# Moving the output transposes of six chunks from TensorE to VectorE in a two-layer recurrent kernel

### Which function is being tuned?

```python
f, i = sigmoid(x @ W_f.T + b_f), sigmoid(x @ W_i.T + b_i)
f, i = f / (f + i + 1e-8), i / (f + i + 1e-8)
u = i * (x @ W_h.T + b_h)
L = cumsum(log(f + 1e-8), axis=1)                  # over the 64 steps
scale = exp(L[:, -1:] - concat([0, L], 1)[:, :-1])
x1 = x + cumsum(scale * u, axis=1) + exp(L) * cond[:, None]
h = cond
for t in range(64):                                # the serial part
    h = tanh(x1[:, t] @ Wx + b + h @ Wh)
    out[:, t] = x1[:, t] + h
```

### Which lines change?

VectorE transposes the summed chunk in 32x32 blocks straight from `den` into `o_rows`, for chunks 0 to 5; eight DMAs of 128-byte runs put the blocks of a chunk where they belong. Chunk 6 goes the old way, and chunk 7 keeps its own path. ScalarE's PSUM copies of chunks 0 to 5 go, and so do TensorE's waits for them. The order of VectorE's list, of ScalarE's early list and of the tables is another throughout.

```diff
+        def out_block(c, q, h):
+            rows = out[h * 32:(h + 1) * 32, c * T:(c + 1) * T, :]
+            return rows.rearrange("b t (a q r) -> q b (t a) r", a=HALVES, q=4)[q]
...
         SPLIT_AFTER = [{},
                        {3: ((2, 0),), 4: ((2, 1),)},
-                       {1: ((3, 0),), 2: ((3, 1),), 7: ((4, 0),)},
-                       {0: ((4, 1),), 6: ((5, 0),), 7: ((5, 1),)},
-                       {6: ((6, 0), (6, 1))},
-                       {4: ((7, 0),)},
+                       {1: ((3, 0), (3, 1))},
+                       {0: ((4, 0),), 1: ((4, 1),), 7: ((5, 0), (5, 1))},
+                       {6: ((6, 0),), 7: ((6, 1),)},
+                       {7: ((7, 0),)},
                        {0: ((7, 1),)},
...
         TRANSPOSES = [{},
-                      {3: 1, 7: 2, 11: 1, 15: 4},
...
-                      {3: 1, 7: 3, 15: 3, 19: 1}]
+                      {},
...
+                      {7: 1, 15: 3, 19: 1, 23: 3}]
-        PIECES = [{27: 6, 31: 2},
...
-                  {1: 1, 3: 1, 7: 2, 9: 1, 15: 2, 20: 1, 23: 5, 26: 4, 27: 2, 30: 2, 31: 3},
-                  {7: 4, 9: 3, 12: 1, 15: 1, 19: 1, 23: 3, 27: 2, 28: 3, 29: 2, 31: 4},
+        PIECES = [{27: 1, 29: 4, 31: 3},
...
+                  {3: 2, 7: 4, 11: 2, 15: 4, 19: 2, 23: 4, 27: 2, 30: 1, 31: 3},
+                  {7: 3, 11: 2, 15: 4, 19: 3, 23: 4, 27: 4, 31: 4},
...
-            for c in range(NCH - 1):
-                sp.wait_ge(o_rows_ready, 2 * c + 2)
-                for j in range(2):
-                    sp.dma_start(pair_rows(c, j), ...)
+            for c in range(NCH - 2):
+                sp.wait_ge(o_rows_ready, c + 1)
+                for h in range(2):
+                    for q in range(4):
+                        rows = o_rows[q * 32:(q + 1) * 32, c % 2, h * T * B:(h + 1) * T * B]
+                        sp.dma_start(out_block(c, q, h), rows.rearrange("b (n r) -> b n r", r=32))\
+                            .then_inc(o_stored[c % 2], 16)
...
-            nc.scalar.preload_act_table_set("sigmoid_and_others")
             split_x(0)
...
             sigmoids(0)
+            split_x(2)
             inverses((0,))
-            split_x(2)
...
                 if c >= RING:
-                    dve.wait_ge(o_in_psum, T // 2 * (c - RING + 1))
+                    dve.wait_ge(o_rows_ready, c - RING + 1)
...
+            def transpose_out(c):
+                for th in range(2):
+                    dve.wait_ge(o_sum[c % 2][th], 16 * (c // 2 + 1))
+                ...
+                if c >= 2:
+                    dve.wait_ge(o_stored[c % 2], 128 * (c // 2))
+                rows = o_rows[:, c % 2, :].rearrange("p (h t a r) -> p t h (a r)", h=2, t=T, a=HALVES)
+                nc.vector.transpose(rows, den[:, c % RING].rearrange("p a (m s) -> p m a s", s=32))\
+                    .then_inc(o_rows_ready, 1)
```

More of the change, by code:

```diff
@@ L111, in build @@
         o_in_psum = sem("o_in_psum")
+        o_late_rows_ready = sem("o_late_rows_ready")
+        o_first_rows_ready = sem("o_first_rows_ready")
         o_rows_ready = sem("o_rows_ready")
@@ L173, in build @@
         OUT_AFTER = [{},
[L174 to L180, removed]
+                     {},
+                     {},
+                     {},
+                     {},
+                     {},
+                     {},
+                     {3: ((6, 0),), 5: ((6, 1),)}]
         STEP_ORDER = (((0, 0), (1, 0), (0, 1), (1, 1)), ((0, 0), (0, 1), (1, 0), (1, 1)))
         TRANSPOSES = [{},
[7 rows of a table removed]
-        PIECES = [{27: 6, 31: 2},
[6 rows of a table removed]
+                      {},
+                      {},
+                      {},
+                      {},
+                      {},
+                      {},
+                      {7: 1, 15: 3, 19: 1, 23: 3}]
+        PIECES = [{27: 1, 29: 4, 31: 3},
[6 rows of a table added]
                   {}]
@@ L225, in _ @@
                 load_x(n)
-            for c in range(NCH - 1):
-                sp.wait_ge(o_rows_ready, 2 * c + 2)
-                for j in range(2):
[L229 to L233, removed]
+            for c in range(NCH - 2):
[5 more added lines that the diff above has]
+                            .then_inc(o_stored[c % 2], 16)
+            sp.wait_ge(o_late_rows_ready, 2)
+            for j in range(2):
+                sp.dma_start(pair_rows(NCH - 2, j),
+                             o_rows[j * B:(j + 1) * B, (NCH - 2) % 2, :].rearrange("b (k d) -> b k d", d=D))\
+                    .then_inc(o_stored[(NCH - 2) % 2], 16)
             for k, part in ((1, slice(0, 3 * D)), (2, slice(3 * D, 4 * D))):
+                if k == 1:
+                    sp.wait_ge(o_first_rows_ready, 1)
                 sp.wait_ge(o_last_rows_ready, k)
@@ L238, in _ @@
                                  o_rows[j * B:(j + 1) * B, (NCH - 1) % 2, part]).then_inc(o_stored[1], 16)
-            sp.wait_ge(o_stored[0], 32 * (NCH // 2))
-            sp.wait_ge(o_stored[1], 32 * (NCH // 2 + 1))
+            sp.wait_ge(o_stored[0], 128 * (NCH // 2 - 1) + 32)
+            sp.wait_ge(o_stored[1], 128 * (NCH // 2 - 1) + 64)
         @block.gpsimd
@@ L339, in out_rows @@
             def out_rows(c, part):
[L340 to L344, removed]
+                act.wait_ge(o_in_psum, 2 * part + 2)
+                if part == 0:
+                    act.wait_ge(o_stored[c % 2], 128 * (c // 2))
                 nc.scalar.activation(o_rows[:, c % 2, 2 * part * D:2 * (part + 1) * D],
-                                     ps[:, 4 * (c % 2) + part], ACT.Copy).then_inc(o_rows_ready, 1)
+                                     ps[:, 4 * (c % 2) + part], ACT.Copy).then_inc(o_late_rows_ready, 1)
             def move_candidate(c):
@@ L381, in _ @@
             layer1_weight()
+            first_state()
             split_x(5)
-            first_state()
             sigmoids(4)
@@ L387, in _ @@
             sigmoids(5)
+            split_x(7)
             move_candidate(7)
-            split_x(7)
             sigmoids(6)
@@ L392, in _ @@
             move_candidate(6)
+            nc.scalar.preload_act_table_set("sigmoid_and_others")
             sigmoids(7)
@@ L408, in _ @@
             act.wait_ge(o_last_in_psum, 2)
-            act.wait_ge(o_stored[(NCH - 1) % 2], 32 * ((NCH - 1) // 2))
+            act.wait_ge(o_stored[(NCH - 1) % 2], 128 * ((NCH - 1) // 2))
             nc.scalar.activation(o_rows[:, (NCH - 1) % 2, 0:2 * D].rearrange("p (k d) -> p k d", k=2),
                                  ps[:, 4 * (NCH % 2) + 2].rearrange("p (k d) -> p k d", k=2), ACT.Copy)\
-                .then_inc(o_rows_ready, 1)
+                .then_inc(o_first_rows_ready, 1)
         @block.vector
@@ L571, in first_layer @@
                                             q_s[:, c, :, half_cols(th)], ALU.add).then_inc(x1_ready, 1)
+            def transpose_out(c):
+                for th in range(2):
+                    dve.wait_ge(o_sum[c % 2][th], 16 * (c // 2 + 1))
+                if c < 2 and moved_out(f"rows {c}"):
+                    dve.wait_ge(w_moved_ready, moved_out(f"rows {c}"))
+                if c >= 2:
[3 more added lines that the diff above has]
+                    .then_inc(o_rows_ready, 1)
             def x1_rest(c, th):
@@ L583, in bias_to_psum @@
                 dve.wait_ge(h_ready, HALVES * T * (c - 1))
-                if bank < 2:
-                    dve.wait_ge(o_rows_ready, 2 * (c - 2) + bank + 1)
                 nc.vector.tensor_copy(ps[:, 4 * (c % 2) + bank:4 * (c % 2) + bank + n, 0:T // 2 * B],
@@ L628, in _ @@
             chunk_split(2)
+            ratio(0)
             i_by_den(0)
-            ratio(0)
-            denominator(1)
             suffix(0, 7)
+            chunk_split(3)
             suffix(0, 6)
             suffix(0, 5)
-            chunk_split(3)
             suffix(0, 4)
             suffix(0, 3)
+            suffix(0, 2)
+            denominator(1)
             denominator(2)
-            suffix(0, 2)
             suffix(0, 1)
@@ L651, in _ @@
             suffix(1, 2)
-            i_by_den(1)
             suffix(1, 1)
             suffix(1, 0)
+            suffix(2, 7)
             weight_split(2)
+            i_by_den(1)
             chunk_split(5)
[L657 to L662, removed]
             suffix(2, 6)
@@ L667, in _ @@
             suffix(2, 2)
+            denominator(3)
+            denominator(4)
+            chunk_split(6)
             suffix(2, 1)
+            i_by_den(2)
+            suffix(2, 0)
+            layer1_weight_rest()
             ratio(3)
-            ratio(4)
-            suffix(2, 0)
             by_suffix(1)
@@ L675, in _ @@
             suffix(3, 5)
+            i_by_den(3)
             suffix(3, 4)
-            i_by_den(3)
             suffix(3, 3)
@@ L680, in _ @@
             suffix(3, 1)
-            chunk_split(7)
+            ratio(4)
             suffix(3, 0)
             suffix(4, 7)
+            suffix(4, 6)
+            suffix(4, 5)
```

(174 more changed lines are left out.)

### What does the profiler show before the change?

The page is one execution under the profiler, slowest core; times in us unless marked ns, Lnnn a source line. Parts: engine busy times, 40 slices in busy tenths (PEclk is TensorE's granted clock), DMA queues, the critical chain, the costliest instruction groups (busy, mean ns, idle before and its releaser), DMA issues.

```text
span 186.0 us, 3101 instructions
## 1 busy us (share of the span) xinstructions
PE 174.2 (94%) x1155; PEld 156.2 (84%) x1155; DVE 134.5 (72%) x291; ACT 120.1 (65%) x244; POOL 24.4 (13%) x28
## 2 busy tenths in 40 slices
PE   6599999799999999998999999999999999999790
PEld 6478788678888888887899999999999999999680
DVE  0045396799999999999999999999999591400041
ACT  5319997999998998755431574756655656463350
POOL 1000000000200103231022012220222211222000
PEclk9999999999999999999999999999999999999999
DMA  4996351240230144999140347174651736625444
GB/s 104 234 247 167 100 125 36 77 115 0 55 63 0 34 78 85 184 183 197 31 62 0 56 74 155 20 150 60 121 108 19 154 56 107 122 37 133 59 112 113
DMA packets 12910, 17.83 MB, mean 96 GB/s; under 512 B 2080, under 2 KB 10720, under 8 KB 12896
## 3 DMA queue, kind: packets, MB, share of 16 engines
q0 software_dynamic: 4960, 7.87, 25.6%
q1 hardware_dynamic: 6848, 9.77, 21.0%
q10 hardware_dynamic: 1088, 0.00, 0.3%
HBM read 5.57 MB, written 4.19 MB: 53 GB/s over the span
## 4 chain that ended last, share of the span: by engine, by line
PE 32%; issue 30%; DVE 12%; ACT 8%; POOL 7%; DMA 6%; SPq 1%; POOLq 0%; DVEq 0%
PE ps L1086 8%; POOL den L261 7%; PE ps L944 6%; PE ps L950 5%; PE ps L946 5%; PE ps L1065 4%; DMA h_t<-in_L_cond_W_i 3%; DMA den<-h_t 3%; DVE suf L472 3%; PE ps L935 3%; ACT den L304 2%; ACT q_s L296 1%; ACT L301 1%; DVE q_s L454 1%; DVE den L433 1%
## 5 line engine op out<-in xcount | busy, mean ns | idle before, releaser
L1086 PE MATMUL ps<-h_t,wh_f 128*128 128x128 f32 x504 | 72.5, 282 | 0.4 <-ACT h_t L332 0.4
L1086 PEld LDWEIGHTS ps<-h_t,wh_f 128*128 128x128 f32 x504 | 63.8, 191 | 3.1 <-ACT h_t L332 1.3
L332 ACT ACTIVATE h_t<-ps,bias 128x64 f32<-128x64 f32 x112 | 32.8, 314 | 37.9 <-PE ps L1086 34.4
L944 PE MATMUL ps<-x_hi,wt_lo 128*128 128x512 f32 x96 | 38.2, 398 | 0.0
L946 PE MATMUL ps<-x_hi,wt_hi 128*128 128x512 f32 x96 | 37.5, 390 | 0.0
L950 PE MATMUL ps<-x_lo,wt_hi 128*128 128x512 f32 x96 | 29.7, 391 | 0.0
L261 POOL DMA_DIRECT2D den<-h_t x14 | 16.7, 1195 | 69.2 <-ACT h_t L332 69.2
L944 PEld LDWEIGHTS ps<-x_hi,wt_lo 128*128 128x128 f32 x96 | 18.1, 188 | 4.1 <-issue 0.6
L950 PEld LDWEIGHTS ps<-x_lo,wt_hi 128*128 128x128 f32 x96 | 18.0, 188 | 4.0 <-DVE x_lo L419 0.3
L946 PEld LDWEIGHTS ps<-x_hi,wt_hi 128*128 128x128 f32 x96 | 18.1, 188 | 3.4
L540 DVE SCALAR_TENSOR_TENSOR r_d<-r_d 128x128 f32<-128x128 f32 x64 | 18.2, 285 | 0.4
(11 more groups left out here) (70 smaller groups left out, 233.4 us busy)
## 6 DMA issues: line engine op xcount, KB each, us to landing
x_rows<-in_x SPq DMA_DIRECT2D x16, 256.0 KB, 4.1
x_lo<-x_hi POOLq DMA_DIRECT2D x8, 512.0 KB, 5.2
den<-h_t POOLq DMA_DIRECT2D x14, 256.0 KB, 3.8
out_x<-x_rows SPq DMA_DIRECT2D x14, 256.0 KB, 3.3
out_x<-x_rows SPq DMA_DIRECT2D x2, 192.0 KB, 2.7
h_t<-in_L_cond_W_f SPq DMA_DIRECT2D x1, 256.0 KB, 5.4
h_t<-in_L_cond_W_i SPq DMA_DIRECT2D x1, 256.0 KB, 6.4
h_t<-in_L_cond_W_h SPq DMA_DIRECT2D x1, 256.0 KB, 7.7
```

The costliest lines, as they stand in the source:

```text
L332: nc.scalar.activation(h, z, ACT.Tanh, bias=bias[:, 3, a:a + 1]).then_inc(h_ready, 1)
L944: last = nc.tensor.matmul(to, w_lo[:, dk, rows], x_hi[:, c, dk], start=dk == 0, stop=False, skip_group_check=True)
L1086: return nc.tensor.matmul(bank[:, :, cols(t // 2)], wh_f[:, dk, a * P:(a + 1) * P], twice, start=False, stop=dk == 1, skip_group_check=True)
```

### What were the times without the change?

| | |
|---|---|
| time, median of 3 | 187.86 us (187.05 to 189.97) |
| the profiled execution | 187.82 us; span 186.0 us |
| granted TensorE clock, mean | 0.999 |
| PE busy | 174.2 us (94%), 1155 matmuls |
| DVE busy | 134.5 us (72%) |
| ACT busy | 120.1 us (65%) |
| DMA written to HBM | 4.19 MB |

### What was expected?

The prediction took TensorE as gapless from 86 us, with VectorE setting the pace into chunk 6; gains of 0.9 us there and 1.0 us in chunk 7, less small stalls, made about 2 us: 186.0 us, range 182.5 to 191.0.

### Did it help?

Change in run time: -2.8%.

The changed kernel takes 182.39 us (182.11 to 182.68), beside 188.11 us before; the ratio is 0.972 (95% interval 0.969 to 0.974). One of the four runs of the kernel before, 189.97 us, was a slow one; without it that median is 187.86 us, and the gain is 5.5 us.

What follows compares the result with a forecast made beforehand.

Steps and rivals of the forecast that it cites:

- TensorE: 48 transposes at 0.11 us, 5.3 us at the most: On gapless TensorE, 48 of 56 output transposes go; four cost 0.44 us, so 5.3 us is the most this gives.
- One VectorE transpose like any 128x1024 pass, 1.22 us: On VectorE, each moved output transpose was priced like other 128x1024 passes, 1.22 us; six are 7.3 us.
- No gain up to chunk 4: Two transposes ahead of chunk 5's first-layer sum (+2.4), three decay steps behind it (-0.9): done at 135.5 us, no gain until there.
- VectorE needs 11.4 us per chunk from then on and sets the pace into chunk 6: After chunk 5's sum, VectorE's steps, passes, rests, product and transpose total some 11.4 us per chunk, setting the pace into chunk 6.
- the sixteen small prefix and decay steps: Part of VectorE's work per chunk after chunk 5's first-layer sum: sixteen small steps, priced at 5.1 us.
- the forecast's 0.9 us of gain in these chunks: VectorE sets the pace into chunk 6, and only there some 0.9 us come back.
- the forecast's best case: VectorE wins its time back early and the kernel takes 183 us.
- About 1 us in chunk 7 from the later slots: In chunk 7 TensorE stood 1.4 us for the late accumulation; transposes one step later save about 1 us.
- ScalarE's twelve copies are off the path: ScalarE loses twelve evictions of 0.59 us each, taken to be off the path.
- The way to slower, 192.5 us: Transposes cost twice as much, or 128-byte runs delay accumulating DMAs; ScalarE waits in order for chunk 7's sum: 192.5 us.
- 1.25 us of lead: Before chunk 4's steps want chunk 5 as filling, the lead is 1.6 us, of which the two splits take 1.25.
- 4,096 runs of 128 bytes per chunk might hold up the accumulating DMAs: Part of the way to slower: 4,096 runs of 128 bytes per chunk delay the accumulating DMAs, 5.34 us before.

### Why was the prediction wrong?

The forecast was 186.0 us, 182.5 to 191.0, and the kernel takes 182.39 us. The direction was right, the gain (about 2 us) was less than half of the 5.5 us measured.

The main cause of the measured gain: in chunks 4 to 6 of the recurrence TensorE has no gap (between 136 and 166 us no matmul waits, before or after), the move of the output transposes to VectorE takes work off it there, and the new places of ScalarE's splits and of TensorE's projection pieces let the recurrence run on while VectorE is busier. Those three chunks take 31.1 us instead of 34.7. Neither half does it alone. With the new order alone the kernel took 187.94 us, with the move alone 191.23 us, and with both 182.39 us, against 187.6 to 187.9 us for the kernel before.

- **TensorE: 48 transposes at 0.11 us, 5.3 us at the most.** Their price was right where TensorE is the bound: 24 stand-in transposes put back into chunks 4 to 6 lengthened those chunks by 2.3 us, 0.097 us each, and the kernel by 1.9 us. Put back into chunks 1 to 3 they cost 0.6 us. As a ceiling the 5.3 us did not hold in kind: all 48 put back, together with ScalarE's copies but without any wait, gave only 2.9 us back, and with the order equal the whole move is worth 5.6 us. The other 2.7 us, by difference, are put down to the waits of TensorE on the old way out in this order, for the accumulating DMA and for ScalarE's copy of a bank, of which that kernel's trace shows 2.4 us. The kernel before, in its own order, shows one such wait, 1.4 us in chunk 7; what makes up the 1.3 us of the 3.6 that the 24 stand-ins leave over was not isolated.
- **One VectorE transpose like any 128x1024 pass, 1.22 us.** It takes 1.238 us. The Trainium skill, in "Vector Engine (DVE) Microarchitecture Reference", section "The reshape front-end and per-opcode configuration", says that the 32x32 array in front of the lanes sustains one element per cycle and lane in a transpose; the trace agrees in that a transpose takes as long as an addition of the same size, 1,238 ns beside 1,220 ns.
- **No gain up to chunk 4.** Right: chunk 3 ends at 135.35 us instead of 135.57. Chunk 5's first-layer sum, the VectorE pass that completes the chunk's x1, was forecast for 135.5 us and done at 134.9. That VectorE holds up these chunks, as the forecast has it, is not shown; that 24 stand-ins cost only 0.6 us there fits it.
- **VectorE needs 11.4 us per chunk from then on and sets the pace into chunk 6.** This is the step that failed. From chunk 5's first-layer sum to chunk 6's VectorE took 9.2 us, and TensorE ran its chunks in 10.4 us without waiting. The term that was mis-sized is the sixteen small prefix and decay steps: 5.1 us by 0.32 us each, the rate of a run of one chain; in the new list the two chains take turns and a step starts every 0.20 us, 3.3 us for sixteen. That rate stood in the timeline of the kernel before as well:

```profile
120.00 0.28 DVE L532 TENSOR_TENSOR q_s<-q_s 128x128 f32<-128x128 f32 x1
120.20 0.28 DVE L540 SCALAR_TENSOR_TENSOR r_d<-r_d 128x128 f32<-128x128 f32 x1
120.41 0.28 DVE L532 TENSOR_TENSOR q_s<-q_s 128x128 f32<-128x128 f32 x1
```

The long passes likewise start the next one after 1.14 us, not 1.22. So chunk 6's sum was done at 144.1 us, where the forecast's rate gives 146.9, and the forecast's 0.9 us of gain in these chunks was 3.6 us. This is near the forecast's best case, in which VectorE wins its time back early and the kernel takes 183 us. No run changed VectorE's order and nothing else. The nearest are two runs with the move and the old split and piece tables: with the new lists, and the later slots in chunk 7, chunk 6's sum is done at 144.3 us instead of 147.3, and the kernel takes 188.58 us instead of 191.23.
- **About 1 us in chunk 7 from the later slots.** The end became 1.5 us shorter, but in the changed kernel the slots are not needed for it: with the old slots put back the kernel took 182.72 us, no difference that the intervals show, because the last accumulating DMA landed in 3.8 us instead of 5.34. Where it lands late the forecast fits: in the kernel with the new order alone, which has the later slots, it took 5.31 us, and the end was 14.5 us long instead of 15.7. That the DMA would land early was not foreseen.
- **ScalarE's twelve copies are off the path.** Right: put back alone, with nothing that waits for them, they gave 182.55 us.
- **The way to slower, 192.5 us: ScalarE waits in its order for a late sum.** It did not happen in the changed kernel, whose table puts the splits behind later steps. With the move alone, on the old lists and tables, ScalarE waited 7.3 us for VectorE's sums and the kernel took 191.23 us. With the old split and piece tables alone put back it took 188.58 us and ScalarE waited 5.3 us, though VectorE's sums of chunks 5 and 6 came within 0.2 us of the changed kernel's. The two tables were not separated. The forecast put the splits down as 1.25 us of lead and did not ask what their new places change.
- **4,096 runs of 128 bytes per chunk might hold up the accumulating DMAs.** They hardly did: the median landing went from 3.8 to 4.0 us, and TensorE waits for none of these DMAs in the changed kernel. No run put the old stores alone back.

### What carries over to other kernels?

When work moves from a full engine to one that feeds it, look at the point in a third engine's list where it waits for that feed. Here the places of ScalarE's splits and TensorE's pieces decided between 182.39 and 188.58 us, that is between a gain and a small loss. Price a chain of small instructions from the start-to-start distance of the pattern that the new list will have, not from their duration and not from another pattern. And a stand-in for the removed instructions, without their waits, tells what the slots were worth, and by difference what is left for the waits.

### What did the hardware show?

VectorE starts a 128x128 step 0.20 us after the one before when the two belong to different chains, and 0.33 us after when it waits by semaphore for the result of that one, though each shows 0.28 us of duration.

The 128-byte stores were cheap here. From the changed kernel's page and its DMA view, from the whole span: packets, MB and share of 16 engines for each queue, then the median time to landing; the second block is the queue of loads and stores of the kernel before.

```profile
q0 software_dynamic: 4960, 7.87, 26.7%
q1 hardware_dynamic: 28928, 9.77, 25.0%
...
den<-h_t POOLq DMA_DIRECT2D x14, 256.0 KB, 4.0
out_x<-x_rows SPq DMA_DIRECT2D x50, 64.0 KB, 2.2
```

```profile
q1 hardware_dynamic: 6848, 9.77, 21.0%
```

The queue of loads and stores has 28,928 packets instead of 6,848 for the same 9.77 MB, and its share rises from 21.0% of 186.0 us to 25.0% of 180.7, that is from 625 to 723 us of engine time summed over the 16 engines, 4.4 ns for each packet more. The accumulating DMAs land in 4.0 us instead of 3.8, and TensorE waits for none of them. The Trainium skill, in "DMA: Bandwidth & Descriptors", section "Why small descriptors are slow (HBM only)", tells of a fixed overhead for each packet; the trace agrees in that the same bytes in more packets took 98 us more of engine time.
